# First layer's attention: the mask product between the two orders of score products, and the inverse sums spread by one reciprocal

## What was changed

The product with the mask comes after the first order's products and ahead of the second order's, and the second order takes its column parts from the last to the first. The semaphore `scored` is signalled by the last of these. The reciprocal reads the two sums of a tile as a broadcast of 128 columns and writes inv_b; the copy, the small buffer inv and the semaphore inv_made are gone.

```diff
-                for order in range(2):
-                    q = (QK[G % 2][:, 0], Qs[G % 2])[order]
-                    for k0 in range(0, width[m], BANK):
-                        k1 = min(k0 + BANK, width[m])
-                        pe.matmul(out[:, k0:k1], q[:, head, i * P:(i + 1) * P], QK[G % 2][:, 1, head, k0:k1],
-                                  start=(order == 0), stop=(order == 1 and k1 < width[m]))
-                pe.matmul(out[:, i * P:width[m]], c.identb[:], c.causal[:], start=False, stop=True).then_inc(scored, 1)
+                parts = [(k0, min(k0 + BANK, width[m])) for k0 in range(0, width[m], BANK)]
+                for k0, k1 in parts:
+                    pe.matmul(out[:, k0:k1], QK[G % 2][:, 0, head, i * P:(i + 1) * P], QK[G % 2][:, 1, head, k0:k1],
+                              start=True, stop=False)
+                pe.matmul(out[:, i * P:width[m]], c.identb[:], c.causal[:], start=False, stop=False)
+                for k0, k1 in reversed(parts):
+                    last = pe.matmul(out[:, k0:k1], Qs[G % 2][:, head, i * P:(i + 1) * P],
+                                     QK[G % 2][:, 1, head, k0:k1], start=False, stop=True)
+                last.then_inc(scored, 1)
...
-                dve.reciprocal(inv[:, p % 2, :], total[:, p % 4, :]).then_inc(inv_made, 1)
-                dve.wait_ge(inv_made, p + 1)
-                dve.tensor_copy(inv_b[p % 2][:], inv[:, p % 2, :].unsqueeze(2).broadcast_to([P, U, HD0]))\
+                dve.reciprocal(inv_b[p % 2][:], total[:, p % 4, :].unsqueeze(2).broadcast_to([P, U, HD0]))\
                    .then_inc(inv_ready, 1)
```

More of the change, by code:

```diff
@@ L364, in attend_wide @@
         total = s.sbuf("total", [P, 4, U], F32)
-        inv = s.sbuf("inv", [P, 2, U], F32)
         inv_b = [s.sbuf(f"inv_b{i}", [P, U, HD0], F32) for i in range(2)]
@@ L374, in attend_wide @@
         side = s.psum("side", [P, BANK])
-        (scored, maxed, exped, t_done, inv_made, inv_ready, pv_done, ctx_done) = (
-            s.sem(n) for n in ("scored", "maxed", "exped", "t_done", "inv_made", "inv_ready", "pv_done", "ctx_done"))
+        (scored, maxed, exped, t_done, inv_ready, pv_done, ctx_done) = (
+            s.sem(n) for n in ("scored", "maxed", "exped", "t_done", "inv_ready", "pv_done", "ctx_done"))
         (projected, rope_read, valued, v_read, parts_turned, t_read, outed, o_read, roped, hi_done, lo_done, gated) = (
```

## The program it belongs to

```python
logits = jnp.einsum('bqhd,bkhd->bhqk', q, k)
causal = jnp.where(jnp.tril(jnp.ones((s, s), dtype=bool))[None, None], 0.0, NEG_INF)
probs = jax.nn.softmax(logits + causal, axis=-1)
ctx = jnp.einsum('bhqk,bkhd->bqhd', probs, v).reshape(b, s, H * D)
```

## Baseline

| | before |
|---|---|
| time, median of 3 runs | 1301.08 us (1300.72 to 1303.81) |
| the profiled execution's own time | 1298.97 us |
| its span | 1297.2 us |
| granted TensorE clock, mean of the span | 0.94 |
| busy in 340 to 400 us: TensorE matmul | 58.28 of 60.00 us |
| the same: VectorE | 46.33 us |
| the same: ScalarE | 39.15 us |
| the same: GpSimd | 15.44 us |
| the same: granted TensorE clock | 1.00 |
| mask product at 421.60 us to the start of a side job's first product (421.65) | 0.05 us |

### One profiled run, no edit

One profiled execution on the slowest core, in us unless ns is written; L12 is line 12 of the kernel. 1 busy time (PEld: TensorE's weight loads), 2 busy tenths in 40 slices (PEclk: granted clock), 3 DMA queues, 4 the chain that ended last, 5 costly groups with the idle time before them and its releaser, 6 DMA issues. The chain is left out here.

```text
span 1297.2 us, 25798 instructions
## 1 busy us (share of the span) xinstructions
PE 1103.7 (85%) x9455; PEld 746.2 (58%) x9455; DVE 847.1 (65%) x1785; ACT 673.7 (52%) x1493; POOL 343.5 (26%) x362
## 2 busy tenths in 40 slices
PE   5799999999999999999958899487888888531898
PEld 4476777767677677777755796332333332331577
DVE  5787777777787777777743233688888883354343
ACT  3766666666666666666632112336777678400221
POOL 3433222222222222220014002380111111102672
PEclk9899999999999999999978999799999999655899
DMA  4101510010001001010014594122200000030342
GB/s 154 34 17 25 188 25 10 17 18 17 14 6 25 9 18 18 2 26 10 1 42 160 155 296 148 30 34 34 35 2 2 2 2 2 7 115 2 79 75 30
DMA packets 61987, 61.22 MB, mean 47 GB/s; under 512 B 17280, under 2 KB 52016, under 8 KB 61744
## 3 DMA queue, kind: packets, MB, share of 16 engines
q1 hardware_dynamic: 53776, 51.94, 15.1%
q0 software_dynamic: 4352, 5.38, 2.2%
q10 hardware_dynamic: 3744, 2.36, 0.6%
HBM read 40.51 MB, written 13.71 MB: 42 GB/s over the span
## 5 line engine op out<-in xcount | busy, mean ns | idle before, releaser
L717 ACT ACTIVATE prob<-score,negmax 128x128 f32<-128x128 f32 (+7 forms) x256 | 191.9, 749 | 41.1 <-DVE negmax L604 38.0
L604 DVE TENSOR_REDUCE negmax<-score 128x1 f32<-128x128 f32 (+7 forms) x256 | 192.1, 750 | 21.5 <-PE score L486 19.0
L1658 ACT ACTIVATE PT<-st 128x512 f32<-128x512 f32 (+3 forms) x360 | 154.8, 503 | 58.0 <-PE st L1560 55.2
L501 PE MATMUL probT_ps<-identf,prob 128*128 128x128 f32 x1152 | 175.2, 276 | 9.8 <-DVE probT L559 8.2
L501 PEld LDWEIGHTS probT_ps<-identf,prob 128*128 128x128 f32 x1152 | 129.5, 141 | 58.0 <-issue 47.0
L522 PE MATMUL ctx_ps<-probT,V 128*64 128x128 f32 x2304 | 154.0, 278 | 0.0
L1709 DVE TENSOR_REDUCE parts<-mx 128x2 f32<-128x1024 f32 (+3 forms) x160 | 137.4, 900 | 25.1 <-PE mx L1536 24.0
L559 ACT COPY probT<-probT_ps 128x128 f32<-128x128 f32 (+3 forms) x192 | 87.0, 453 | 125.0 <-PE probT_ps L501 87.5
L559 DVE COPY probT<-probT_ps 128x128 f32<-128x128 f32 (+3 forms) x192 | 112.2, 585 | 58.7 <-PE probT_ps L501 41.3
L522 PEld LDWEIGHTS ctx_ps<-probT,V 128*64 128x64 f32 x2304 | 123.1, 136 | 21.1 <-issue 20.0
L678 POOL TENSOR_TENSOR parts<-turned,parts 128x512 f16<-128x512 f32 x56 | 65.1, 1162 | 226.3 <-ACT parts L698 226.3
(11 more groups left out here) (293 smaller groups left out, 1977.6 us busy)
## 6 DMA issues: line engine op xcount, KB each, us to landing
w_expert<-stacked SPq DMA_DIRECT2D x24, 768.0 KB, 4.6
Qs<-QK SPq DMA_DIRECT2D x16, 256.0 KB, 3.7
stacked<-L_ffn_W SPq DMA_DIRECT2D x2, 2048.0 KB, 12.5
Qs<-QK SPq DMA_DIRECT2D x16, 128.0 KB, 2.6
Qs<-QK SPq DMA_DIRECT2D x32, 64.0 KB, 2.2
stacked<-L_ffn_W SPq DMA_DIRECT2D x8, 256.0 KB, 5.6
w_up<-L_ffn_w SPq DMA_DIRECT2D x8, 256.0 KB, 3.6
w_down<-L_ffn_w SPq DMA_DIRECT2D x8, 256.0 KB, 4.6
```

Of the source, the lines that this page charges most:

```text
L501: last = pe.transpose(probT_ps[q % 2][:, (j % 4) * P:(j % 4 + 1) * P], prob[m % 2][:, j * P:(j + 1) * P], c.identf[:])
L604: dve.tensor_reduce(negmax[:, m % 4:m % 4 + 1], score[m % 2][:, 0:width[m]], AX_X, ALU.max, negate=True).then_inc(maxed, 1)
L717: act.activation(prob[m % 2][:, 0:width[m]], score[m % 2][:, 0:width[m]], ACT.Exp, bias=negmax[:, m % 4:m % 4 + 1], accum_out=total[:, p % ...
L1658: act.activation(PT[e % RINGS][:, r, 0:width], score_bank(n)[:, 0:width], ACT.Exp)\
```

## A guess before measuring

The prediction took TensorE to bound the first layer's attention, busy 97 to 99% of each stretch from 100 to 580 us. It summed 22 us more and 10 us less to +12 us, 1313 us, range 1297 to 1336.

## Timing with the edit

Slower: a run takes 0.82% more time than it did.

| | before | after |
|---|---|---|
| time, median of 6 runs | 1300.33 us | 1310.69 us |
| ratio to before, 95% interval | | 1.0082 (1.0063 to 1.0100) |
| span of the profiled execution | 1297.2 us | 1310.9 us |
| first score product of item 0 to that of item 255 (the items' stretch) | 602.78 us | 608.68 us |

What follows compares the result with a forecast made beforehand.

Steps and rivals of the forecast that it cites:

- A reciprocal isn't priced like a copy: VectorE's reciprocal: 153 ns for 2 columns, 253 ns for 16, about 7.1 ns a column, so an estimated 1,050 ns for 128.
- Most of the added VectorE work fits its idle time, and what hurts is the wait for inv_b: First layer's attention: 70 us more VectorE work mostly fits idle time, but TensorE's waits for inv_b, about 30, grow.
- 30 waits grow by 0.55 us each, and later row maxima and bank copies add 6 us: 22 us: First layer's attention: TensorE's longer waits for inv_b cost 16 us, later row maxima and bank evacuations perhaps 6: 22 us more.
- The gap behind the mask product is a late weight load, and it hides behind a wide last product: 8 to 12 us: TensorE, ahead of the transposes: gaps of about 0.1 us at perhaps 100 of 256 items close, 8 to 12 us saved.
- -10 and +22: First layer's attention: 10 us less from closed TensorE gaps; 22 us more from late inv_b, row maxima and bank evacuations.

## Review

### Why the prediction was right in its sum, and where its steps missed

**What the time did.** The kernel went from 1300.33 to 1310.69 us, +10 us; the forecast was +12. The main cause is VectorE's reciprocal over 128 columns, which takes 943 ns at the end of VectorE's work on an item, where the small reciprocal and the copy took 504, and so signals inv_b late to a TensorE that is about to transpose it. With this reciprocal alone the kernel took 1314.53 us, ratio 1.0093 (1.0065 to 1.0122), and the stretch in which the items are worked off grew by 9.9 us. With the new order of products alone it took 1296.82 us, ratio 0.9964 (0.9944 to 0.9983), and that stretch shrank by 3.3 us. In the changed kernel, which has both, it grew by 5.9 us; another 6.7 us of its profiled execution lie behind the stretch.

**"A reciprocal isn't priced like a copy": held.** From 153 ns for 2 columns and 253 ns for 16 the estimate was 1,050 ns for 128. Measured were 943 ns, and 443 ns for 48 columns in an added instruction, so (943 - 153) / 126 = 6.3 ns a column. The Trainium skill, "VectorE: DVE Perf Modes", section "First, the fixed hardware budget", says that the reciprocal is an iterative divide with a repeat count of 8; the trace agrees as far as a reciprocal over 128 columns took 943 ns where the undisturbed copy of the same shape took 228 ns. How many cycles the repeats take was not measured.

**"Most of the added VectorE work fits its idle time, and what hurts is the wait for inv_b": held, and shown.** An added instruction of 443 ns per tile behind the signal of inv_b, 56.7 us of VectorE in all, left the kernel at a ratio of 1.0009 (0.9988 to 1.0030). In the changed kernel, moving the long reciprocal ahead of VectorE's copy out of the transposes' bank, without shortening it, took TensorE's matmul idle for inv_b from 9.7 to 1.5 us (100 to 620 us) and the kernel to a ratio of 1.0003 (0.9979 to 1.0027) to the kernel before. That kernel has the new order too: its items' stretch is still 3.4 us longer than with the order alone, because the idle time for the bank copies rose from 7.3 to 12.6 us.

**"30 waits grow by 0.55 us each, and later row maxima and bank copies add 6 us: 22 us": the mechanism was right, the size more than double what was measured.** In 39 places ahead of an inverse's transpose the distance grew, but by 0.22 us each, 8.5 us in all; with the reciprocal alone the items' stretch grew by 9.9 us. The mean of the copy, 351 ns, hid two kinds: 0.23 us in the 54 tiles where no GpSimd instruction overlapped it and 0.44 us on average in the 74 where one did. In 28 of the 39 places TensorE had waited for inv_b before the change, and there the copy was of the slow kind: the pair took 0.71 to 0.74 us, against 0.94 for what replaced it. In the other 11 inv_b had been ready 0.29 to 0.55 us early, and this slack took part of the delay. And the other delays came to 1.0 us, as the added instruction shows, and not to 6.

**"The gap behind the mask product is a late weight load, and it hides behind a wide last product: 8 to 12 us": this step failed.** The gaps are there, 17.0 us in 56 places where some 100 of 0.1 us were assumed, but they are waits for the bank that the transposes write. In the place that the prediction read, ScalarE's copy out of the bank ended at 423.79 us, the weight load began at 423.90 and the transposes at 423.93; in the changed kernel these are 428.13, 428.24 and 428.27, with a 512-column product ahead in place of the mask product. 17.5 us of gaps remain after. The order gave 3.3 us of the stretch in another place, the side jobs: the mean record of a project job's product went from 629 to 609 ns, which fits a float32 weight load of some 190 ns that has a wide product to hide behind; that cause was read from the traces and not tested by itself.

**Why the sum came out near.** -3.3 and +9.9 us in the stretch against a forecast of -10 and +22: both terms were too large, by 7 and by 12 us, and the errors went against each other. The terms as measured make +6.6 us, about half of the 12 us that were forecast for the kernel. That the whole time came out at +10 us is luck in part: some 4 us of it lie outside the items' stretch, mostly behind it, and the forecast had no term for them.

### What to carry to other kernels

Where a chain of two short instructions is replaced by one long one, price it at the places where the consumer arrives first or nearly so, with the duration that the old pair had in those places and not with its mean, less the slack that was there. An engine with idle time can take more work almost for nothing (here 57 us in a stretch of 603 cost 1.0 us), if the work stands behind the signal that another engine waits for. And before a gap is put down to "issue", look at when the buffer that the next instruction writes was emptied: a constant distance from the end of that copy (here 0.14 us) points to a wait, and a wider product ahead of it did not close it here.

### What the runs showed of the hardware

**Beside a GpSimd instruction a copy took longer, and a reciprocal did not.** The copy that spreads the inverse, in before (ns, shortest, median, longest), and the reciprocal that replaced it:

```profile
L613 DVE COPY inv_b<-inv x128: 226/228/680, 52.0 to 653.6; 128x128 f32<-128x128 f32 x128
```

```profile
L612 DVE RECIPROCAL inv_b<-total x128: 939/943/947, 53.0 to 660.5; 128x128 f32<-128x128 f32 x128
```

The copy took 0.23 us without a GpSimd instruction beside it (54 times, all about 0.23) and up to 0.68 us with one (74 times, mean 0.44). The reciprocal that reads its two sums in the same broadcast took 0.94 us in both cases (31 and 97 times). The Trainium skill, "GPSIMD Engine Reference", section "1. Specifications", says that GpSimd's interfaces to SBUF are shared with VectorE and contend with VectorE instructions in a two-port performance mode or with two SBUF inputs; the trace agrees as far as the copy goes. That the copy ran in such a mode is inferred from its duration and was not tested by itself.

**What comes behind the items.** From the last item's first score product to the end, the profiled executions took 649.1 us (before), 649.1 (new order alone) and 648.8 (added instruction behind the signal), but 655.8 (changed kernel), 653.3 (long reciprocal alone) and 652.8 us (long reciprocal moved ahead). The three with the long reciprocal fall behind at the same places. By 29 us behind that product, where TensorE begins the next stage, they are 0.5 to 1.0 us late; with the reciprocal at the end of VectorE's work, 0.5 us of it is lost at the last tile's inverse. At 75 to 78 us, in the first layer's experts, they lose another 2.4 to 2.5 us. There the granted TensorE clock goes to its lower level (1.2 GHz, 0.50 of full speed), for 3.4 us in the first three kernels and for 10.2 us in these. The mean clock of 20 us around it is the third number from the end of each row, and 0.74 over 20 us is about 10 us at half of full speed; first before, then in order the changed kernel, the long reciprocal alone and the long reciprocal moved ahead:

```profile
715.00:735.00 20.00, 15.34 (x114) 14.26 (x114) 5.41 (x13) 2.62 (x5) 0.00 (x0) 0.91 0.31 94
```

```profile
722.00:742.00 20.00, 15.29 (x95) 14.27 (x94) 4.23 (x10) 1.79 (x3) 0.00 (x0) 0.74 0.16 44
726.00:746.00 20.00, 15.10 (x93) 14.08 (x93) 4.24 (x10) 1.79 (x3) 0.00 (x0) 0.74 0.15 38
715.00:735.00 20.00, 15.36 (x95) 14.34 (x94) 4.43 (x11) 2.39 (x4) 0.00 (x0) 0.74 0.19 59
```

The profiled execution of the changed kernel has one more such stretch of 10.2 us, from 894.2 us of its span on, which no other trace has, and loses another 2.4 us in it:

```profile
890.00:910.00 20.00, 16.78 (x117) 5.70 (x116) 15.56 (x22) 12.94 (x29) 2.54 (x4) 0.74 0.33 54
```

**What stays open.** The longer stretch at the lower clock came in all three traces with the long reciprocal and in none of the three without. Whether the change brings it about, and how, was not tested. It fits the timed ratio of the reciprocal alone (about 12 us, interval 8.5 to 15.9), which is larger than the 9.9 us of its items' stretch.
